# A fused adaLN block: scores and transposed scores in turn in four shared PSUM banks, first stage unrolled

### Which function is being tuned?

```python
mod = (_silu(c) @ wmod).reshape(16, 6, 1, -1)
sa, ca, ga, sb, cb, gb = (mod[:, i] for i in range(6))
ga, gb = (2 * (g >= 0) - 1) * maximum(abs(g), 0.25)      # for both gates
h = layernorm(x) * (1 + ca) + sa
x = x + ga * attention(h, w_qkv, b_qkv, w_o, b_o)        # softmax over 256 keys, 16 heads
h = layernorm(x) * (1 + cb) + sb
probs = softmax(h @ router_w.T)                          # 8 experts, top-p weights with p = 0.9
w = top_p_weights(probs, 0.9)
out = 0
for e in range(8):
    out = out + (silu(h @ gate_w[e].T) * (h @ up_w[e].T)) @ down_w[e].T * w[:, e:e + 1]
x = x + gb * out
```

### What does the change do?

Scores and transposed scores no longer have two banks each. They are computed in groups of four heads (8 matmuls) that all use banks 0 to 3, scores in the even slots and transposed scores in the odd slots of an iteration. A group waits until the group in the slot before it has been read: scores for the exponential, transposed scores for the maximum. So VectorE has one maximum of 2,048 elements every second slot instead of one of 1,024 in every slot, and ScalarE likewise with its exponentials. Gate/up pieces stay in bank 5; the spare bank for them at the end of the stage comes into use some slots later. In the queues: on PE the router moves behind the gate/up piece of slot 2 and the transposed maxima behind that of slot 3; on VectorE the products of pieces 2 and 4 move ahead of other work, as does the second expert's share in slot 5; on ScalarE the exponential of slot 1 stands behind the second layer norm's work, q, tanh and the high half of k change places. k gets a tile of its own instead of sharing that of q; the second layer norm's normalised tile shares that of the first. The hardware loop is gone: all 20 iterations are written out. In the diff, hunks that only rename a semaphore's count or pass fewer arguments are left out.

```diff
--- before.py
+++ after.py
@@ -140,7 +140,7 @@
         nb2 = sb("nb2", [P, TT])
-        xn2 = sb("xn2", [P, TT, D])
+        k32 = sb("k32", [P, KD, S])
         hT = sb("hT", [P, KD, S])
@@ -173,8 +173,8 @@
-        k32, aT = q32, hT
-        gate_s, gate_m = xn2[0:B, :, :], h2T[0:B, :, :]
+        xn2, aT = xn1, hT
+        gate_s, gate_m = at[0:B, :, :, :].rearrange("b k q c -> b k (q c)"), h2T[0:B, :, :]
         bvb = proj[:, 0, :].rearrange("p (k m) -> p k m", k=KD)
@@ -286,28 +286,27 @@
+        def spare_bank(c, slot):
+
+            return isinstance(c.n, int) and (c.n, slot) >= (B + 1, 5) and slot % 2 == 1
+
         def early_bank(c, slot):
-            if not isinstance(c.n, int) or c.n <= B or slot % 2 == 0:
+            if not spare_bank(c, slot):
                 return 5
...
-        def exp_pair(c, slot):
-
-            return (c.at(-1), slot - 4) if slot >= 4 else (c.at(-2), slot + 4)
-
-        def max_pair(c, slot):
-
-            return (c, slot - 3) if slot >= 3 else (c.at(-1), slot + 5)
-
-        def run_stage_one(engine, iteration):
-
-            for n in range(-1, 6):
-                iteration(Batch(n // 2, n % 2))
-            with engine.Fori(3, (B - 2) // 2) as half:
-                iteration(Batch(half, 0))
-                iteration(Batch(half, 1))
-            for n in range(B - 2, B + 4):
+        def exp_group(c, slot):
+
+            return (c.at(-1), slot // 2 - 2) if slot >= 4 else (c.at(-2), slot // 2 + 2)
+
+        def max_group(c, slot):
+
+            return (c, slot // 2 - 2) if slot >= 4 else (c.at(-1), slot // 2 + 2)
+
+        def run_stage_one(iteration):
+
+            for n in range(-1, B + 4):
                 iteration(Batch(n // 2, n % 2))
@@ -751,7 +750,12 @@
                 wait(act, s[f"nb{of}_ready"], n + 1)
-                wait(act, s[f"t{of}_done"], n)
+                if of == 1:
+                    wait(act, s["t1_done"], n)
+                    wait(act, s["t2_done"], n - 3)
+                else:
+                    wait(act, s["t1_done"], min(n + 4, B) if isinstance(n, int) else n + 4)
+                    wait(act, s["t2_done"], n)
                 for t in range(TT):
@@ -788,15 +792,13 @@
             def exponentials(c, slot):
-                b, pair = exp_pair(c, slot)
+                b, group = exp_group(c, slot)
                 if b.real:
-                    wait(act, s["scT_done"], PAIRS * b.n + pair + 1)
-                    if pair % 2 == 0:
-                        wait(act, s["pv_done"], GROUPS * b.n + pair // 2 - 1)
-                    r = 2 * (pair % 2)
-                    act.activation(prob[:, pair // 2 % 2, r:r + 2, :, :].rearrange("p a b c -> p (a b c)"),
-                                   bank[:, 2:4, :].rearrange("p a b -> p (a b)"),
+                    wait(act, s["scT_done"], GROUPS * b.n + group + 1)
+                    wait(act, s["pv_done"], GROUPS * b.n + group - 1)
+                    act.activation(prob[:, group % 2, :, :, :].rearrange("p a b c -> p (a b c)"),
+                                   bank[:, 0:4, :].rearrange("p a b -> p (a b)"),
                                    ACT.Exp, scale=1.0 / SS).then_inc(s["exp_done"], 1)
@@ -846,12 +847,15 @@
+                exponentials(q, 1)
+                hidden_high(q, 0)
+                tanh_piece(q, 1)
                 if q.real:
...
                     wait(act, s["qp_done"], q.n + 1)
-                    wait(act, s["kl_ready"], q.n)
+                    wait(act, s["ql_ready"], q.n)
                     for m in range(2):
@@ -859,9 +863,6 @@
                     act.activation(qh[:, :, :], q32[:, :, :], ACT.Copy).then_inc(s["qh_ready"], 1)
-                exponentials(q, 1)
-                hidden_high(q, 0)
-                tanh_piece(q, 1)
                 if first_time(q, B + 3):
@@ -870,27 +871,27 @@
-                exponentials(q, 2)
                 hidden_high(q, 1)
...
                     wait(act, s["kp_done"], q.n + 1)
-                    wait(act, s["ql_ready"], q.n + 1)
+                    wait(act, s["kl_ready"], q.n)
                     for m in range(2):
...
                                        bias=bias_s[:, 2 + m:3 + m]).then_inc(s["k32_ready"], 1)
+                tanh_piece(q, 2)
+                if q.real:
                     wait(act, s["k32_ready"], 2 * (q.n + 1))
-                    wait(act, s["sc_done"], PAIRS * q.n - PAIRS)
+                    wait(act, s["sc_done"], GROUPS * q.n - GROUPS)
                     wait(act, s["scr_written"], 64 * q.n - 64)
                     act.activation(kh[:, q.par, :, :], k32[:, :, :], ACT.Copy).then_inc(s["kh_ready"], 1)
-                tanh_piece(q, 2)
+
+                exponentials(q, 3)
+                hidden_high(q, 2)
                 if b3.real:
...
                     act.activation(pexp[:, :, :], lsh[:, :, :], ACT.Exp, scale=1.0 / GU_SCALE).then_inc(s["pexp_ready"], 1)
-
-                exponentials(q, 3)
-                hidden_high(q, 2)
                 tanh_piece(q, 3)
@@ -900,7 +901,6 @@
-                exponentials(q, 4)
                 hidden_high(q, 3)
@@ -940,11 +939,12 @@
                     modulated(hT, misc[1], 0, ahead.n, "hT_ready")
+                hidden_high(q, 6)
+                if ahead.real:
                     wait(act, s["hT_ready"], 2 * (ahead.n + 1))
...
                 exponentials(q, 7)
-                hidden_high(q, 6)
                 tanh_piece(q, 7)
@@ -1228,14 +1228,14 @@
             def maxima(c, slot):
-                b, pair = max_pair(c, slot)
+                b, group = max_group(c, slot)
                 if b.real:
-                    wait(dve, s["sc_done"], PAIRS * b.n + pair + 1)
-                    if pair == 0:
+                    wait(dve, s["sc_done"], GROUPS * b.n + group + 1)
+                    if group == 0:
                         wait(dve, s["nmt_done"], b.n)
-                    odd, col = pair % 2, 2 * (pair // 2)
-                    dve.tensor_reduce(mx[:, :, odd, col:col + 2].rearrange("p t i -> p i t"),
-                                      bank[:, 0:2, :].rearrange("p i (t s) -> p i t s", t=TT),
+                    odd, col = group % 2, 4 * (group // 2)
+                    dve.tensor_reduce(mx[:, :, odd, col:col + 4].rearrange("p t i -> p i t"),
+                                      bank[:, 0:4, :].rearrange("p i (t s) -> p i t s", t=TT),
                                       AX.X, ALU.max).then_inc(s["max_done"], 1)
@@ -1296,13 +1295,13 @@
                 maxima(q, 2)
+                gated_piece(q, 2)
                 if q.real:
                     wait(dve, s["qh_ready"], q.n + 1)
-                    wait(dve, s["sc_done"], PAIRS * q.n - PAIRS)
+                    wait(dve, s["sc_done"], GROUPS * q.n - GROUPS)
                     for odd in range(2):
...
                 route(route_logits)
-                gated_piece(q, 2)
                 if first_time(q, 3):
@@ -1311,7 +1310,6 @@
                     dve.tensor_scalar(nm[:, :], bank[0:H, 7, 0:S], -1.0 / MAXK, None, ALU.mult).then_inc(s["nm_ready"], 1)
-                maxima(q, 3)
                 turned_back(b2, q, 0)
@@ -1321,18 +1319,18 @@
                 route(route_sum)
+                gated_piece(q, 4)
                 turned(b2, 1)
-                route(route_probabilities, route_order)
-                gated_piece(q, 4)
+                route(route_probabilities)
                 if first_time(q, 1):
...
-                turned_back(b2, q, 1)
-                maxima(q, 5)
                 if not first_time(q, B + 3):
                     second_share(b4)
+                turned_back(b2, q, 1)
+                route(route_order)
                 gated_piece(q, 5)
@@ -1358,13 +1356,12 @@
                     statistics(bn2, parts2, mv2, 2, xr[:, b2.par, :, :], b2.n)
-                maxima(q, 7)
                 gated_piece(q, 7)
...
                     first_late(1)
-            run_stage_one(dve, iteration)
+            run_stage_one(iteration)
@@ -1580,13 +1577,11 @@
                             pe.wait_ge(s["bov_ready"], 1)
-                    if which == 5:
-                        wait(pe, s["hfe_ready"], CHUNKS * a.n + i - (1 if isinstance(c.n, int) and (c.n, slot) > (B + 1, 0) else 0))
-                    else:
-                        pe.wait_ge(s["max_done"], PAIRS * B)
-                        wait(pe, s["hfe_ready"], CHUNKS * a.n + i - 1)
-                        if which == 4:
-                            pe.wait_ge(s["tq_ready"], KD * B)
+                    if spare_bank(c, slot):
+                        pe.wait_ge(s["exp_done"], GROUPS * B)
+                    wait(pe, s["hfe_ready"], CHUNKS * a.n + i - (1 if isinstance(c.n, int) and (c.n, slot) >= (B + 1, 5) else 0))
+                    if which == 4:
+                        pe.wait_ge(s["tq_ready"], KD * B)
                     tokens = bass.ds(S * a.n, S)
@@ -1624,41 +1619,48 @@
-                b, pair = max_pair(c, slot)
```

(83 more changed lines are left out.)

### Where does the old version spend its time?

One profiled execution on the slowest core, in us unless ns is written; L12 is line 12 of the kernel. 1 busy time (PEld: TensorE's weight loads), 2 busy tenths in 40 slices (PEclk: granted clock), 3 DMA queues, 4 the chain that ended last, 5 costly groups with the idle time before them and its releaser, 6 DMA issues. The chain is left out here.

```text
span 1335.6 us, 27843 instructions
## 1 busy us (share of the span) xinstructions
PE 1253.3 (94%) x9884; PEld 804.0 (60%) x9884; DVE 1007.1 (75%) x1862; ACT 685.8 (51%) x1312; POOL 632.0 (47%) x706
## 2 busy tenths in 40 slices
PE   5779999999999999889999999999999999998997
PEld 3346666666666666666565666656656666665655
DVE  4778777777777776655565777988797798889888
ACT  3576666666666666554344443543443453444342
POOL 3245555555555555455455334334333533435775
PEclk8789999999999999999999999999999999999999
DMA  6432222222222232101000100010010003000132
GB/s 197 111 94 69 68 69 69 60 67 67 65 61 67 58 107 55 29 10 48 0 1 1 48 1 1 1 48 1 1 48 1 1 1 111 1 1 25 45 98 88
DMA packets 81963, 63.34 MB, mean 47 GB/s; under 512 B 7329, under 2 KB 76865, under 8 KB 81729
## 3 DMA queue, kind: packets, MB, share of 16 engines
q1 hardware_dynamic: 81856, 61.95, 16.6%
HBM read 44.99 MB, written 16.81 MB: 46 GB/s over the span
## 5 line engine op out<-in xcount | busy, mean ns | idle before, releaser
L1568 PE MATMUL bank<-h2h,gu_h 128*128 (+2 forms) x640 | 188.9, 295 | 18.5 <-DVE hf_e L1216 15.3
L1237 DVE TENSOR_REDUCE mx<-bank 128x4 f32<-128x1024 f32 x128 | 155.9, 1218 | 43.3 <-PE bank L1637 42.6
L1568 PE MATMUL bank<-h2h,gu_l 128*128 (+2 forms) x640 | 188.0, 294 | 0.0
L1568 PE MATMUL bank<-h2l,gu_h 128*128 (+2 forms) x640 | 188.0, 294 | 0.0
L714 POOL TENSOR_TENSOR kst<-q,qst 128x512 f16<-128x512 f32 x80 | 93.1, 1164 | 198.0 <-ACT qst L1018 198.0
L798 ACT ACTIVATE prob<-bank 128x1024 f32<-128x1024 f32 x128 | 130.4, 1019 | 99.6 <-PE bank L1653 99.5
L1946 PE MATMUL bank<-dn_h,qst 128*128 128x256 f16 x640 | 174.5, 273 | 1.4 <-DVE acc L1372 1.2
L1946 PE MATMUL bank<-dn_h,kst 128*128 128x256 f16 x640 | 174.4, 273 | 0.0
L1946 PE MATMUL bank<-dn_l,qst 128*128 128x256 f16 x640 | 174.4, 273 | 0.0
L562 POOL TENSOR_TENSOR hid_el<-hf_e,hid_eh 128x256 f16<-128x256 f32 x128 | 87.3, 682 | 151.2 <-ACT hid_eh L788 149.2
L1055 ACT ACTIVATE prob<-bank 128x512 f32<-128x512 f32 x80 | 47.9, 598 | 197.9 <-PE bank L1889 197.9
(11 more groups left out here) (233 smaller groups left out, 3297.4 us busy)
## 6 DMA issues: line engine op xcount, KB each, us to landing
qst<-q_scratch SPq DMA_DIRECT2D x96, 64.0 KB, 3.0
kst<-k_scratch SPq DMA_DIRECT2D x96, 64.0 KB, 3.1
xa<-in_x SPq DMA_DIRECT2D x16, 256.0 KB, 2.9
staged<-in_gate_t SPq DMA_DIRECT2D x8, 512.0 KB, 3.8
staged<-in_up_t SPq DMA_DIRECT2D x8, 512.0 KB, 4.7
staged<-in_down_t SPq DMA_DIRECT2D x8, 512.0 KB, 5.6
xr<-in_x SPq DMA_DIRECT2D x16, 256.0 KB, 2.7
residual<-xr SPq DMA_DIRECT2D x16, 256.0 KB, 2.2
```

The lines of the kernel that those rows point to most:

```text
L1237: dve.tensor_reduce(mx[:, :, odd, col:col + 2].rearrange("p t i -> p i t"), bank[:, 0:2, :].rearrange("p i (t s) -> p i t s", t=TT), AX.X, ...
L1568: mm = pe.matmul(dst, w, a, start=(i == 0), stop=(i == len(terms) - 1))
```

### How long did it take before?

| what | value |
|---|---|
| time, median of 3 runs | 1340.12 us (1338.23 to 1343.28) |
| profiled execution, its own time | 1337.31 us |
| its span | 1335.6 us |
| mean granted TensorE clock | 0.986 |
| PE busy | 1253.3 us (94%) |
| DVE busy | 1007.1 us (75%) |
| ACT busy | 685.8 us (51%) |
| POOL busy | 632.0 us (47%) |

### What did the forecast say?

TensorE was taken to bound stage one. Holes -21 us, switches and loop's end -3 us, stage end +5 us and start +2 us sum to -17 us: 1323 us, 1305 to 1342 us in 8 of 10 cases.

### Faster or slower?

Run time went down by 2.4%.

The changed kernel takes 1308.61 us (median, 1306.02 to 1309.1) against 1339.35 us for the kernel before in the same comparison: ratio 0.9761, 95% interval 0.9737 to 0.9786. That is 30.7 us less, where 17 us less was forecast; the time lies inside the range.

A forecast was written before the change was run, and what follows sets the result against it.

The forecast's parts named there:

- TensorE bounds stage one: Stage one: TensorE's only named waits from 300 to 500 us are 6.7 us for gated products and 4.5 us for the second share.
- The change removes no matmul: Stage one: the matmuls stay and reads of scores halve, but VectorE and ScalarE are off the path.
- two times the 0.39 us of a four-matmul set: Scores groups on TensorE: the set's part of a chain of about 3.2 us over the four banks.
- fewer switches between kinds of matmul: TensorE in stage one: with the loop's end, may give another 3 us.
- 1.5 us of 2.3 us of holes come back in an iteration: TensorE's full iterations: earlier gated products and second share give this back in some 14 iterations, -21 us.
- hidden holes: TensorE in stage one: drain that modelled ends hide, taking 1.9 us of waits per period to holes of 2.3 us.
- A period of 34.0 us: Stage one's iteration: 47 maxima in 200 us, eight to a batch, make this period.
- The chain over four banks: Groups in banks 0 to 3: set, then maximum or exponential, about 3.2 us, a shortest slot's length; little cost in full iterations.
- The end of the stage costs 5 us: End of stage one: slots have less work, so the chain and the later spare bank bind, +5 us.
- its start 2 us: Start of stage one: costs likewise to the end, +2 us.
- The way to the other side: Odd slots: queued exponential, tanh and gated products end each 0.8 us late, +51 against -24 us; slower by over 0.5%: 0.14.

### Why the prediction had the direction and the range right, and where its sum was wrong

The main cause of the 30.7 us is time of TensorE itself, which was busy almost without a hole in stage one. Eight scores matmuls on all four 32-row tiles take 0.33 us, and four on two tiles had taken 0.32 us, so that 64 groups instead of 128 pairs save 64 x (2 x 0.32 - 0.33), 20 us. A group of eight transposed scores, on two tiles of 64 rows, takes 0.55 us where nothing delays it, against 2 x 0.32 us: 64 x 0.1, about 6 us. The totals of the profiled executions agree: TensorE's busy time fell from 1253.3 to 1227.7 us, by 25.6 us, and the rest of the span from 82.3 to 79.7 us, by only 2.6 us.

Writing the loop out, tried alone on the kernel before, brings 5.2 us. The sum of 31 us meets the measured gain more closely than it explains it, as some of what the sets save is lost again at the stage's two ends. In full iterations the account is firmer. The period, the time from one iteration to the next, is 35.2 us before, 34.4 us with the loop alone written out and 32.5 us in the changed kernel. An iteration has four groups of scores, which save 0.31 us each, and four of transposed scores, which save 0.09 us each. They make 1.6 of the last 1.9 us, and 0.3 us are left for shorter waits.

With each scores group cut in two by one small full-height matmul the changed kernel took 1336.0 us, 27.4 us more, and its groups had grown by 64 x 0.43 us, 27.5 us. Its period grew by 1.5 us for 1.7 us of growth in four groups: what a set takes on TensorE is nearly what the kernel pays.

The new order on VectorE is not a second gain beside this, but what lets the first be kept. With groups, a maximum is one instruction of 2.29 us, and what stands behind it starts later. With VectorE's order alone put back the changed kernel took 1332.17 us: the wait for the gated products went from 4.5 to 14.7 us in 200 us, the period from 32.5 to 34.3 us, and of the groups' gain almost nothing was left beside the 1333.48 us that writing out the loop alone gives. This loss is all waiting: TensorE's busy time was 1229.7 us there, 2.0 us more than in the changed kernel, and the rest of the span 100.1 us, 20.4 us more.

In pairs, without groups, the new order on VectorE together with the new places of the router and the transposed maxima on TensorE took 1393.97 us, since a batch's first scores and first transposed scores then come a slot earlier than qe and the negated maxima can be there. Which of the two queues does that harm was not tried. So the groups keep their gain only with VectorE's new order, and the new orders of both queues, tried together, help only with the groups.

Point by point:

- **TensorE bounds stage one.** Right: one small matmul that cut each scores group in two gave it 27.5 us more work, and the kernel took 27.4 us more; an iteration paid 1.5 of its 1.7 us.
- **"The change removes no matmul", and a group costs two times the 0.39 us of a four-matmul set.** This is the step that failed. It counted instructions and doubled a row's modelled duration, where the distance to the next row says 0.32 us, and eight matmuls on four tiles take 0.33. It put 3 us for fewer switches between kinds of matmul and for the loop's end together; the joined sets were worth about 26 us and the loop 5 us.
- **1.5 us of 2.3 us of holes come back in an iteration, 21 us.** Too large. The named waits went from 11.2 to 7.5 us in 200 us, which is 0.7 to 0.8 us an iteration, and most of that drop, to 8.2 us, came by writing out the loop alone. The 0.4 us that were added to 1.9 us for hidden holes were an estimate that no run measures. The order was credited with a gain over the kernel before, but mostly pays for the longer maximum.
- **A period of 34.0 us, from 47 maxima counted in 200 us.** It is 35.2 us by the starts of one instruction five iterations apart (199.8 and 375.8 us); counts in a window are off by what lies at its edges.
- **The chain over four banks, a set and its maximum one after the other, just fits a slot.** Right in full iterations: transposed scores waited for a maximum for 0.3 us in 200 us. The 3.2 us of the sum held no time for hand-over, as two times 0.39 us and two times 1.217 us make 3.21; that it fitted even so is because both terms were too large, 0.33 or 0.55 us for the set and 2.29 us for the maximum.
- **The end of the stage costs 5 us and its start 2 us.** The signs were right, and neither size is far off. From the last transposed maxima (at 547.4 us before, 517.6 us after) to the end of the span the kernels need 788.2 and 789.8 us, 1.6 us more. As these maxima now stand behind a gate/up piece and a group, about 1.9 us of work, the end costs some 3.5 us by this estimate. At the start the waits for maxima and exponentials at scores and transposed scores grew by 7.7 us from 0 to 140 us (from 8.9 to 16.6), but the transposed scores' waits for the negated maxima, 4.9 us, and 2.6 us without a named releaser went. All named waits of PE there make 35.8 us before and 37.6 us after, 1.8 us more.
- **The way to the other side, 1367 us by gated products that queue late in each odd slot.** The mechanism is real but smaller: with VectorE's old order it cost 1.8 us an iteration, not 3.2, and left the kernel at 1332 us, still a little faster than before.

The forecast gain came out too small because what the joined sets save, about 26 us, was left out but for a part of 3 us, while the holes were overrated by only some 11 us (0.75 instead of 1.5 us in 14 iterations). That the time still fell inside the range was helped by luck: the gain credited to the holes stood in for a part of one that was not in the sum.

What the router's and the transposed maxima's places on TensorE are worth by themselves stays open: the run that put them back, 10.5 us over the one with VectorE's order alone, made the router wait for ScalarE's q, 4.5 us in 200 us. ScalarE's new order and the tile of its own for k were not tried alone either, and why the hardware loop cost time is not shown.

### What carries over to other kernels?

Price a set of small tiled matmuls by the distance from its first start to the next kind's first start, and ask how many row tiles it uses: work put on idle row tiles took almost no time here (0.33 us for eight matmuls, 0.32 us for four), and what is saved so pays nearly in full where TensorE is the bound. When a change makes one instruction of an in-order queue twice as long, look at what stands behind it; an order of the queues that is right for the long form can be wrong for the short one, here by 60 us with VectorE's order and two places on TensorE changed together. When an experiment is to take an overlap away, look in its trace whether it did before its time is read.

### What did the runs show of the hardware?

Eight matmuls of 32 rows and 256 columns on four row tiles took 0.33 us whether the tiles were addressed in turn or two at a time with two rounds on each pair. Four on two tiles took 0.32 us, and eight of 49 rows on two tiles of 64 rows 0.55 us. The change between full-height matmuls and a tiled set took about 0.1 us on each side. One full-height matmul of 8 columns between two halves of a scores group cost 0.43 us, of which 0.11 us is its own place and 0.32 us the second half, which then no longer overlaps with the first.
